# Perceiver layer on eight cores: first stage reordered around unit 0's cast, the key projection and the context transfer

## The chip, the cores and the metric

The kernel runs on 8 cores of one Trainium2 chip, each on its own four of 32 batches, with no traffic between cores. The metric is the device time in microseconds of the slowest core. Every time below comes from runs of the kernel before the change and from one profiled execution of it.

## The reference, cut to what matters

One layer of a perceiver: cross attention, an attention block with an MLP, and a routed expert layer, each on a layernormed input and added to x. The change lies in the cross attention, the first stage:

```python
x = x + xattn(_layernorm(x), ctx_512, ctx_512, Wq, bq, Wk, bk, Wv, bv)

def xattn(query, key, value, Wq, bq, Wk, bk, Wv, bv):
    q = jnp.einsum('bld,de->ble', query, Wq) + bq
    k = jnp.einsum('bld,de->ble', key, Wk) + bk
    v = jnp.einsum('bld,de->ble', value, Wv) + bv
    attn = jax.nn.softmax(jnp.einsum('bqe,bke->bqk', q, k), axis=-1)
    return jnp.einsum('bqk,bke->bqe', attn, v)
```

x is 32 x 64 x 512, the context 32 x 512 x 256, all float32.

## The kernel before, in words

A core holds 256 tokens (4 batches of 64) as two tiles t = 0, 1 of 128 tokens, two batches each. All weights stream in as units of 128 x 1024 float32 (512 KB) in the order of `LOADED`: units 0 and 1 are Wq of the cross attention, 2 its transposed Wk, 3 its Wv, 4 and 5 the next block's Wq, 6 and 7 its Wk, 8 and 9 its Wv, and so on. A transfer puts a unit into one of eight slots of `stage` (`unit` in SyncE's program, L415). Then the unit is split in two so that full precision comes from three matmul products: the high half is a cast to fp32r (`highs`, L547 to L555, ScalarE), the low half is stage minus high (`low`, L403 to L406, on GpSimd for `POOL_UNITS`, else on VectorE). High halves count on the semaphore `hi_split`, low halves on `lo_dve` and `lo_pool`. A transposed activation is split in the same way: ScalarE casts it out of PSUM (`high_halves`, L556), VectorE subtracts (`low_halves`, L773).

The first stage: x is normalised (VectorE, with the inverse root on GpSimd), transposed by TensorE (L1124) and split; units 0 and 1 give the queries q (`stationary`, L1149). The keys are never formed: q times Wk transposed (unit 2) is a vector per token in the context's space, `aT`, and aT times the transposed context `ctxT` gives the scores (L1246). The part of the score that comes from the key's bias is a number per token, s0 = q times bk, made by 16 matmuls of two columns (`by_key_bias`, L1231) and added inside the softmax (L803 to L810). Then come the softmax (ScalarE, L587), the transposed probabilities, their product with the context (L1259), and the product with unit 3 (L1171), whose result plus x is x1. x1 of tile 0 and of tile 1 are normalised, transposed and split into `xT` again. The next block's query projection of tile 0 (units 4, 5), key projection of tile 0 (6, 7), query projection of tile 1, transposes of the queries of tile 0, and so on, follow on TensorE in this order.

Each engine runs its own program in the order in which it is written, and a wait at its head holds back all behind it. On ScalarE the casts of units stand between other steps: `highs(8)` (units 7 and 8) stands between `norm_high("x1", 0)` and `norm_high("x1", 1)`, the casts of the two tiles' transposed x1. Unit 8 is the first that reuses a slot of `stage`. All transfers go through SyncE's one queue in the order x, identity, units 0 and 1, columns, unit 2, `ctxT` (2 MB), unit 3, first half of the context (1 MB), constants, biases, second half (1 MB), units 4 to 7, `rows` (2 MB), unit 8, unit 9 and on.

## Time and profile before

| what | value |
|---|---|
| median of 3 runs | 172.05 us (172.0 to 172.47) |
| the profiled execution, its own time | 171.54 us |
| its span (first to last instruction, slowest core) | 169.7 us, cores from 167.7 to 169.7 us |
| TensorE busy | 157.8 us, 93% of the span |
| VectorE, ScalarE, GpSimd busy | 107.6, 68.6, 62.7 us |
| share of TensorE in the chain that ended last | 81% |
| moved from memory | 31.54 MB read |

Span times count from a core's first instruction. The profiled execution took 1.84 us more than its span, and half a microsecond less than the median of the runs. A row of the timeline reads: start, duration, engine, line, operation, tiles written and read, shapes, count, and in brackets how long the engine had been idle before it and what it waited for. "PEclk" is the share of full speed that TensorE's clock was granted.

### The profile page before, as it was taken

Reading aid. Unit: us, or ns where it says so; the run is one execution under the profiler, and the core shown is the slowest. Engines: PE = TensorE matmul, PEld = TensorE weight load, DVE = VectorE, ACT = ScalarE, POOL = GpSimd, SP = SyncE. Lnnn points to the kernel's source line nnn. Section 1 sums busy time; section 2 is a strip of 40 time slices with the busy share of each in tenths; the row PEclk is TensorE's granted clock in tenths of the full one; section 3 lists DMA queues with packets and bytes.
Section 4 is the critical chain, followed back from the end, with each engine's and each line's share of the span. In section 5 each row is a group of like instructions: output and inputs, shape, how many; then the busy total and the mean of one; then the engine's idle time right before and its main releaser. Section 6 shows DMA issues by size and latency. Waiting matters only on the chain.

```text
span 169.7 us, 2746 instructions; the slowest of 8 cores (167.7 to 169.7 us)
## 1 busy us (share of the span) xinstructions
PE 157.8 (93%) x1038; PEld 125.8 (74%) x1039; DVE 107.6 (63%) x245; ACT 68.6 (40%) x127; POOL 62.7 (37%) x61
## 2 busy tenths in 40 slices
PE   7859998989999999996989999999999999998992
PEld 2439963648888789963979988998888867876471
DVE  1549205547799998657557775789754527557942
ACT  3074234953634562832716766376602031000230
POOL 1455028099389784927480342360001010000000
PEclk9987999999999999999999999999999999999998
DMA  5899999999999996160331357399994000000003
GB/s 131 216 345 274 346 345 345 313 349 275 342 349 351 329 343 206 14 221 21 118 126 51 96 169 252 87 314 295 335 326 186 0 4 0 0 0 0 4 0 124
DMA packets 8380, 32.24 MB, mean 190 GB/s; under 512 B 1064, under 2 KB 1448, under 8 KB 7856
## 3 DMA queue, kind: packets, MB, share of 16 engines
q1 hardware_dynamic: 8368, 32.07, 58.6%
q8 instruction: 8, 0.13, 0.3%
q14 instruction: 4, 0.03, 0.1%
HBM read 31.54 MB, written 0.52 MB: 189 GB/s over the span
## 4 chain that ended last, share of the span: by engine, by line
PE 81%; DVE 5%; DMA 4%; ACT 4%; issue 2%; POOL 1%; SPq 1%; DVEq 0%; ACTq 0%; POOLq 0%
PE banks L1171 37%; PE banks L1149 18%; PE banks L1124 5%; PE banks L1362 4%; DMA stage<-in_weights 4%; PE banks L1514 2%; PE banks L1259 2%; PE banks L1535 1%; PE banks L1351 1%; PE banks L1500 1%; PE banks L1246 1%; PE banks L1429 1%; PE banks L1160 1%; PE banks L1231 1%; DVE area L771 1%
## 5 line engine op out<-in xcount | busy, mean ns | idle before, releaser
L406 POOL TENSOR_TENSOR ring<-stage,ring 128x1024 fp32r<-128x1024 f32 x18 | 43.7, 2432 | 31.7 <-ACT ring L554 31.6
L554 ACT CAST ring<-stage 128x1024 fp32r<-128x1024 f32 x31 | 31.8, 1057 | 10.5 <-DMA stage<-in_weights 10.5
L1171 PE MATMUL banks<-ring,xT 128*128 128x512 f32 x120 | 30.7, 400 | 0.0
L1171 PEld LDWEIGHTS banks<-ring,xT 128*128 128x128 f32 x120 | 21.7, 188 | 4.2
L1149 PEld LDWEIGHTS banks<-xT,ring 128*128 128x128 f32 x168 | 22.3, 205 | 3.0 <-ACT ring L554 2.7
L1149 PE MATMUL banks<-xT,ring 128*128 128x256 f32 x168 | 22.8, 296 | 1.9 <-ACT xT L561 1.9
L1171 PE MATMUL banks<-ring,gT 128*128 128x512 f32 x96 | 23.6, 394 | 0.0
L1171 PEld LDWEIGHTS banks<-ring,gT 128*128 128x128 f32 x96 | 17.5, 188 | 3.3
L406 DVE TENSOR_TENSOR ring<-stage,ring 128x1024 fp32r<-128x1024 f32 x13 | 17.2, 1343 | 0.8 <-ACT ring L554 0.7
L696 ACT ACTIVATE area<-banks,cols 128x256 f32<-128x256 f32 x16 | 6.7, 471 | 12.1 <-PE banks L1149 10.8
L778 DVE TENSOR_TENSOR xT<-banks,xT 128x256 fp32r<-128x256 f32 x16 | 5.9, 419 | 7.2 <-ACT xT L561 7.0
L1149 PE MATMUL banks<-qT,ring 128*128 128x256 f32 x72 | 9.4, 286 | 0.0
L1149 PEld LDWEIGHTS banks<-qT,ring 128*128 128x128 f32 x72 | 8.8, 191 | 0.2 <-issue 0.2
L1003 DVE CAST gT<-area 128x512 fp32r<-128x512 f32 x8 | 4.2, 528 | 6.2 <-ACT area L696 6.2
L473 POOL TENSOR_SCALAR var_eps_y<-mv_y 128x1 f32<-128x1 f32 x2 | 0.4, 217 | 20.3 <-DVE mv_y L752 20.3
L561 ACT CAST xT<-banks 128x256 fp32r<-128x256 f32 x16 | 5.1, 382 | 6.9 <-PE banks L1124 6.9
L721 ACT COPY area<-banks 128x320 f32<-128x320 f32 x2 | 0.9, 426 | 14.7 <-PE banks L1500 14.7
L1171 PE MATMUL banks<-ring,kT 128*128 128x512 f32 x24 | 6.1, 396 | 0.0
L1004 DVE TENSOR_TENSOR gT<-area,gT 128x512 fp32r<-128x512 f32 x8 | 5.5, 693 | 0.3
L1120 PE MATMUL banks<-idle 128*128 128x512 bf16 x11 | 4.4, 559 | 1.2 <-DVE idle L785 1.2
L1124 PE MATMUL banks<-cst,area 128*128 128x128 f32 x32 | 5.0, 279 | 0.5 <-DVE area L756 0.3
L1362 PE MATMUL banks<-xn,area 128*128 128x128 f32 x32 | 4.0, 280 | 1.4 <-ACT xn L664 1.4
(204 smaller groups left out, 253.3 us busy)
## 6 DMA issues: line engine op xcount, KB each, us to landing
stage<-in_weights SPq DMA_DIRECT2D x38, 512.0 KB, 10.6
area<-in_ctxT SPq DMA_DIRECT2D x1, 2048.0 KB, 15.2
area<-in_ctx SPq DMA_DIRECT2D x2, 1024.0 KB, 18.6
rows<-in_rows SPq DMA_DIRECT2D x1, 2048.0 KB, 26.5
rows<-in_weights SPq DMA_DIRECT2D x4, 512.0 KB, 9.4
area<-in_weights SPq DMA_DIRECT2D x2, 512.0 KB, 12.1
res<-in_x SPq DMA_DIRECT2D x2, 256.0 KB, 3.5
probs<-in_weights SPq DMA_DIRECT2D x1, 512.0 KB, 12.7
```

The costliest lines, as they stand in the source:

```text
L406: return eng.tensor_tensor(half(u, 1), stage[:, in_stage(u), :], half(u, 0).bitcast(fp32), ALU.subtract)
L554: act.copy(half(u, 0), stage[:, in_stage(u), :]).then_inc(hi_split, 1)
L561: act.copy(dst[:, 0, 2 * i:2 * i + 2, tile_cols(t)], split(bank(bk), DC)[:, 2 * i:2 * i + 2, :])\
L696: ins = act.activation(g32[:, u % 2, o, :], bank(H1_BANKS[u % 4])[:, o * TOK:(o + 1) * TOK], ACT.Gelu, bias=b1c[:, f:f + 1])
L778: dve.tensor_tensor(dst[:, 1, 2 * i:2 * i + 2, tile_cols(t)], split(bank(bk), DC)[:, 2 * i:2 * i + 2, :], dst[:, 0, 2 * i:2 * i + 2, tile_ ...
L1003: after(edge(dve.tensor_copy(gT[:, u % G_SLOTS, 0], g32[:, u % 2])))
L1004: dve.tensor_tensor(gT[:, u % G_SLOTS, 1], g32[:, u % 2], gT[:, u % G_SLOTS, 0].bitcast(fp32), ALU.subtract)\
L1120: pe.matmul(bank(bk), idle[:, 0:P], idle[:, :], start=True, stop=True)
L1124: ins = pe.transpose(bank(bk)[:, k * P:(k + 1) * P], in_(k), ident)
L1149: ins = pe.matmul(outs[o], half(u, w)[:, at:at + P], x[:, l, k, :], start=(done[o] == 0), stop=(done[o] == len(PARTS) * DC - 1))
L1171: ins = pe.matmul(out_, x(l, k), half(u, w)[:, k * D:(k + 1) * D], start=(first and k == 0 and n == 0), stop=(last and k == 1 and n == len ...
L1362: ins = pe.matmul(bank(H1_BANKS[u])[:, o * TOK + t * P:o * TOK + (t + 1) * P], native(U_W1[u])[:, at:at + P], raw_T[:, t, k, :], start=(k ...
```

## The change

Seven edits, all in the first stage. Line numbers of the kernel after the change are a few higher than before (554 becomes 563, 561 becomes 570, 406 becomes 409, 1149 becomes 1162, 1231 becomes 1243, 1246 becomes 1256, 1124 becomes 1137).

1. The high half of unit 0 is cast by VectorE, ahead of its low halves of x, and counts on a semaphore of its own; ScalarE begins with the casts of the transposed x.
2. The low half of the key bias (128 x 4) is made by GpSimd, between the low halves of units 0 and 2, where VectorE made it.
3. The bias matmuls leave the place ahead of the key projection. Those of tile 0 (8) stand behind it, those of tile 1 (8) behind the scores of both tiles. The key projection's result goes to banks 4 and 5.
4. The number abias is made in one VectorE instruction where it was two, and s0 stays in PSUM.
5. The transposed context comes in two transfers, one per tile, each row in two pieces of 4 KB, where it was one transfer with rows of 16 KB.
6. ScalarE casts the key bias ahead of unit 2.
7. ScalarE casts units 4 and 5 behind tile 0's attended vector, and unit 6 behind tile 1's; it was all three behind tile 0's.

```diff
--- before.py
+++ after.py
@@ -213,8 +213,7 @@
         o32 = aT[:, :].rearrange("p (t c) -> p t c", t=T)
         aT = aT[:, :].rearrange("p (c q) -> p c q", c=CC)
         minus_half = sb("minus_half", [P, 1])
-        s0 = sb("s0", [P, T])
-        amax = sb("amax", [P, T, 2])
+        amax = sb("amax", [P, T, 1])
         abias = sb("abias", [P, T])
         lsum = sb("lsum", [P, T])
         rl = sb("rl", [P, T])
@@ -264,7 +263,8 @@
         GATE_BANK = 0
         RAW_BANK = 1
         S0_BANKS = (3, 5)
-        XQ_BANKS, XK_BANKS = (0, 1, 6, 7), slice(0, 2)
+        s0_of = [banks[:, b, 2:3] for b in S0_BANKS]
+        XQ_BANKS, XK_BANKS = (0, 1, 6, 7), slice(4, 6)
         Q_BANKS, K_BANKS, V_BANKS = (0, 4), (1, 5), (6, 2)
         QT_BANKS, KT_BANKS = (7, 3), (0, 4)
         LOGIT_BANKS, FK_BANKS = QT_BANKS, K_BANKS
@@ -318,10 +318,10 @@
         in_x = [sem(f"in_x{t}") for t in range(T)]
         in_ident, in_const, in_cols, in_rows, in_bias = (
             sem(n) for n in ("in_ident", "in_const", "in_cols", "in_rows", "in_bias"))
-        in_ctx, in_ctxT = [sem(f"in_ctx{t}") for t in range(T)], sem("in_ctxT")
+        in_ctx, in_ctxT = ([sem(f"{n}{t}") for t in range(T)] for n in ("in_ctx", "in_ctxT"))
         in_unit = [sem(f"in_unit{s}") for s in range(STAGES)]
         in_native = sem("in_native")
-        hi_split = sem("hi_split")
+        first_high, hi_split = sem("first_high"), sem("hi_split")
         lo_dve, lo_pool = sem("lo_dve"), sem("lo_pool")
         unit_mm = sem("unit_mm")
         tile0_mm = sem("tile0_mm")
@@ -367,7 +367,10 @@
 
         def wait_high(eng, u):
 
-            eng.wait_ge(hi_split, len(split_upto(u)))
+            if u == U_XQ:
+                eng.wait_ge(first_high, 1)
+            else:
+                eng.wait_ge(hi_split, len(split_upto(u)) - 1)
 
         def wait_unit(eng, u):
 
@@ -428,7 +431,10 @@
             unit(1)
             sp.dma_start(cols[:, :], d["cols"]).then_inc(in_cols, 16)
             unit(2)
-            sp.dma_start(area[:, HALF:2 * HALF], d["ctxT"]).then_inc(in_ctxT, 16)
+            for t in range(T):
+                mine = slice(t * BPT, (t + 1) * BPT)
+                sp.dma_start(ctxT[:, :, mine, :], d["ctxT"].rearrange("p (c b k) -> p c b k", c=CC, b=BC)[:, :, mine, :])\
+                    .then_inc(in_ctxT[t], 16)
             unit(3)
             for t in range(T):
                 part = slice(t * HALF // T, (t + 1) * HALF // T)
@@ -500,6 +506,9 @@
             pool.wait_ge(pool_chain, v)
             for t in range(T):
                 rsqrt("x", t)
+            lows(0)
+            pool.wait_ge(vec_high, 1)
+            pool.tensor_tensor(bk_pair[:, :, 1], col["x_bk"], bk_pair[:, :, 0].bitcast(fp32), ALU.subtract).then_inc(vec_pairs, 1)
             lows(3)
             quads()
             lows(4)
@@ -546,7 +555,7 @@
 
             def highs(upto):
 
-                upto = split_upto(min(upto, U_GATHERED - 1))
+                upto = split_upto(min(upto, U_GATHERED - 1))[1:]
                 for u in upto[done[0]:]:
                     wait_unit(act, u)
                     if freed_by(u) >= 0:
@@ -564,12 +573,12 @@
             def norm_high(n, t):
                 high_halves(xT, t, XT_BANKS[n][t], xT_mm, XT_NTH[n] * T + t + 1, xT_hi)
 
-            highs(0)
             norm_high("x", 0)
             norm_high("x", 1)
-            highs(2)
+            highs(1)
             act.wait_ge(in_cols, 16)
             act.copy(bk_pair[:, :, 0], col["x_bk"]).then_inc(vec_high, 1)
+            highs(2)
             for u in range(2):
 
                 act.wait_ge(unit_mm, U_XQ + u + 1)
@@ -614,9 +623,10 @@
             attended_copy(0)
             probs_copy(1)
             attended_high(0)
-            highs(6)
+            highs(5)
             attended_copy(1)
             attended_high(1)
+            highs(6)
             norm_high("x1", 0)
             highs(8)
             norm_high("x1", 1)
@@ -788,27 +798,30 @@
                 stats("x", t, res[:, t, :])
             for t in range(T):
                 norm("x", t, xn[:, t, :], res[:, t, :])
+            wait_unit(dve, U_XQ)
+            dve.tensor_copy(half(U_XQ, 0), stage[:, in_stage(U_XQ), :]).then_inc(first_high, 1)
             norm_low("x", 0)
             norm_low("x", 1)
             lows(2)
-            dve.wait_ge(vec_high, 1)
-            dve.tensor_tensor(bk_pair[:, :, 1], col["x_bk"], bk_pair[:, :, 0].bitcast(fp32), ALU.subtract).then_inc(vec_pairs, 1)
             for f in range(DC):
                 dve.wait_ge(qT_hi, f + 1)
                 dve.scalar_tensor_tensor(qT[:, 1, f, :], q_bank(f),
                                          col["x_bq"][:, f:f + 1], qT[:, 0, f, :].bitcast(fp32),
                                          ALU.add, ALU.subtract).then_inc(qT_lo, 1)
-            dve.wait_ge(s0_mm, 1)
             for t in range(T):
-                dve.tensor_reduce(s0[:, t:t + 1], bank(S0_BANKS[t])[:, 0:2], AX, ALU.add).then_inc(s0_ready, 1)
-            dve.wait_ge(s0_ready, T)
-            for t in range(T):
-
+
+                if t == 0:
+                    dve.wait_ge(s0_mm, 1)
+                    dve.tensor_reduce(s0_of[0], bank(S0_BANKS[0])[:, 0:2], AX, ALU.add).then_inc(s0_ready, 1)
                 dve.wait_ge(sc_mm, t + 1)
-                after(edge(dve.tensor_reduce(amax[:, t, 0:1], bank(6 + t), AX, ALU.max)))
-                after(edge(dve.tensor_tensor(amax[:, t, 1:2], amax[:, t, 0:1], s0[:, t:t + 1], ALU.add)))
-                dve.tensor_tensor(abias[:, t:t + 1], s0[:, t:t + 1], amax[:, t, 1:2], ALU.subtract)\
-                    .then_inc(abias_ready, 1)
+                max_done = edge(dve.tensor_reduce(amax[:, t, 0:1], bank(6 + t), AX, ALU.max))
+                if t == 1:
+                    dve.wait_ge(s0_mm, 2)
+                    dve.tensor_reduce(s0_of[1], bank(S0_BANKS[1])[:, 0:2], AX, ALU.add).then_inc(s0_ready, 1)
+                after(max_done)
+                dve.wait_ge(s0_ready, t + 1)
+                dve.scalar_tensor_tensor(abias[:, t:t + 1], amax[:, t, 0:1], s0_of[t], s0_of[t],
+                                         ALU.add, ALU.subtract, reverse1=True).then_inc(abias_ready, 1)
             for t in range(T):
                 dve.wait_ge(probs_ready, t + 1)
                 dve.reciprocal(rl[:, t:t + 1], lsum[:, t:t + 1]).then_inc(rl_ready, 1)
@@ -1223,29 +1236,27 @@
                 stationary(U_XQ + u, [q_bank(2 * u + o) for o in range(2)], xT, both_ready("x") if u == 0 else lambda l, k: None,
                            BY_PART if u == 0 else BY_OUTPUT)
 
-            def by_key_bias(chunks):
-
-                for t in range(T):
-                    for k in chunks:
-                        for l in range(2):
-                            ins = pe.matmul(bank(S0_BANKS[t])[:, 0:2], qT[:, l, k, tile_cols(t)], bk_pair[:, k, :],
-                                            start=(k == 0 and l == 0), stop=(k == DC - 1 and l == 1))
-                return ins
-
+            def by_key_bias(t):
+
+                for k in range(DC):
+                    for l in range(2):
+                        ins = pe.matmul(bank(S0_BANKS[t])[:, 0:2], qT[:, l, k, tile_cols(t)], bk_pair[:, k, :],
+                                        start=(k == 0 and l == 0), stop=(k == DC - 1 and l == 1))
+                ins.then_inc(s0_mm, 1)
+
+            stationary(U_XK, [banks[:, XK_BANKS][:, o, 0:TOK] for o in range(2)], qT, lambda l, k: pe.wait_ge((qT_hi, qT_lo)[l], k + 1), BY_INPUT)
             pe.wait_ge(vec_pairs, 1)
-            pe.wait_ge(qT_lo, 2)
-            by_key_bias(range(2))
-            stationary(U_XK, [banks[:, XK_BANKS][:, o, 0:TOK] for o in range(2)], qT, lambda l, k: pe.wait_ge((qT_hi, qT_lo)[l], k + 1), BY_INPUT)
-            by_key_bias(range(2, DC)).then_inc(s0_mm, 1)
-            pe.wait_ge(in_ctxT, 16)
+            by_key_bias(0)
             pe.wait_ge(aT_ready, 1)
             for t in range(T):
+                pe.wait_ge(in_ctxT[t], 16)
                 for k in range(CC):
                     for bt in range(BPT):
                         b = t * BPT + bt
                         ins = pe.matmul(bank(6 + t)[bt * NQ:(bt + 1) * NQ, :], aT[:, k, b * NQ:(b + 1) * NQ], ctxT[:, k, b, :],
                                         start=(k == 0), stop=(k == CC - 1))
                 ins.then_inc(sc_mm, 1)
+            by_key_bias(1)
 
             def probs_transposes(t):
                 pe.wait_ge(probs_ready, t + 1)
```

ScalarE's start, as its program stands before (xT is the transposed x, ring holds the split units; the wait is in brackets):

```order
L554 ACT_TABLE_LOAD
L554 CAST ring<-stage 128x1024 [waits in_unit0]
L561 CAST xT<-banks 128x2x128 [waits xT_mm]
L561 CAST xT<-banks 128x2x128
L561 CAST xT<-banks 128x2x128 [waits xT_mm]
L561 CAST xT<-banks 128x2x128
L554 CAST ring<-stage 128x1024 [waits in_unit1]
L554 CAST ring<-stage 128x1024 [waits in_unit2]
```

and VectorE's start in the changed kernel, where unit 0's cast now stands:

```order
L766 TENSOR_SCALAR xn<-res,mv_x,rstd_x 128x512 [waits rstd_ready_x] x2
L802 CAST ring<-stage 128x1024 [waits in_unit0]
L788 TENSOR_TENSOR xT<-banks,xT 128x2x128 [waits xT_hi]
L788 TENSOR_TENSOR xT<-banks,xT 128x2x128
L788 TENSOR_TENSOR xT<-banks,xT 128x2x128 [waits xT_hi]
L788 TENSOR_TENSOR xT<-banks,xT 128x2x128
L409 TENSOR_TENSOR ring<-stage,ring 128x1024 [waits hi_split]
```

Unit 0's cast has left ScalarE's head, so the four casts of xT no longer stand behind its wait for the transfer; on VectorE it is ahead of the four low halves of xT.

TensorE from the query projection to the first transposed probabilities, before and then now:

```order
L1149 MATMUL banks<-xT,ring 128x256 x48
L1231 MATMUL banks<-bk_pair,qT 128x2 x8
L1149 MATMUL banks<-qT,ring 128x256 x24
L1231 MATMUL banks<-bk_pair,qT 128x2 x8
L1246 MATMUL banks<-area,aT 64x512 x8
L1124 MATMUL banks<-cst,probs 128x128 x4
```

```order
L1162 MATMUL banks<-xT,ring 128x256 x48
L1162 MATMUL banks<-qT,ring 128x256 x24
L1243 MATMUL banks<-bk_pair,qT 128x2 x8
L1256 MATMUL banks<-area,aT 64x512 x8
L1243 MATMUL banks<-bk_pair,qT 128x2 x8
L1137 MATMUL banks<-cst,probs 128x128 x4
```

The first group of eight bias matmuls moved from ahead of the key projection to behind it, the second from ahead of the scores to behind them.

ScalarE from unit 6 to unit 9 in the changed kernel (the first row is tile 1's attended vector, the waits in_unit0 and in_unit1 beside unit_mm are those of units 8 and 9, which reuse the slots):

```order
L607 ACTIVATE aT<-banks,rl 128x256 [waits rl_ready,pv_mm]
L611 CAST oT<-banks 128x2x128 [waits oT_mm]
L563 CAST ring<-stage 128x1024 [waits in_unit6]
L570 CAST xT<-banks 128x2x128 [waits xT_mm]
L570 CAST xT<-banks 128x2x128
L563 CAST ring<-stage 128x1024 [waits in_unit7]
L563 CAST ring<-stage 128x1024 [waits unit_mm,in_unit0]
L570 CAST xT<-banks 128x2x128 [waits xT_mm]
L570 CAST xT<-banks 128x2x128
L563 CAST ring<-stage 128x1024 [waits unit_mm,in_unit1]
```

Unit 6 moved behind the first two rows; the cast of unit 8 still stands ahead of the casts of tile 1's transposed x1, as it did before.

## Rows read from the trace of the kernel before

**Rows 1.** The page's head; granted clock and GB/s in 40 slices of 4.24 us, slowest core.
```profile
span 169.7 us, 2746 instructions; the slowest of 8 cores (167.7 to 169.7 us)
...
PEclk9987999999999999999999999999999999999998
...
GB/s 131 216 345 274 346 345 345 313 349 275 342 349 351 329 343 206 14 221 21 118 126 51 96 169 252 87 314 295 335 326 186 0 4 0 0 0 0 4 0 124
```

**Rows 2.** The view of all cores: span and mean granted clock.
```profile
core 0: 169.7 us, clock 0.986
core 1: 167.7 us, clock 0.996
core 2: 168.8 us, clock 0.997
...
core 4: 169.2 us, clock 0.990
```

**Rows 3.** Timeline of TensorE, core 0, 8 to 24 us.
```profile
11.28 7.50 PE L1149 MATMUL banks<-xT,ring 128*128 128x256 f32 x48 [1.93 <-ACT xT L561]
18.61 0.95 PE L1231 MATMUL banks<-bk_pair,qT 128*128 128x2 f32 x8
19.43 3.12 PE L1149 MATMUL banks<-qT,ring 128*128 128x256 f32 x24
...
23.31 1.08 PE L1246 MATMUL banks<-area,aT 128*64 128x512 f32 x4
```

**Rows 4.** Timeline of TensorE, core 2, 8 to 27 us.
```profile
10.73 5.99 PE L1149 MATMUL banks<-xT,ring 128*128 128x256 f32 x48 [1.49 <-ACT xT L561]
16.73 1.02 PE L1231 MATMUL banks<-bk_pair,qT 128*128 128x2 f32 x8
17.61 3.12 PE L1149 MATMUL banks<-qT,ring 128*128 128x256 f32 x24
...
21.50 3.65 PE L1246 MATMUL banks<-area,aT 128*64 128x512 f32 x16
...
25.80 0.66 PE L1124 MATMUL banks<-cst,probs 128*128 128x128 f32 x4 [0.65 <-ACT probs L587]
```

**Rows 5.** Timelines of ScalarE and GpSimd, core 0, from 9 us: unit 0's halves.
```profile
9.27 1.04 ACT L554 CAST ring<-stage 128x1024 fp32r<-128x1024 f32 x1 [7.27 <-DMA stage<-in_weights]
10.39 2.36 POOL L406 TENSOR_TENSOR ring<-stage,ring 128x1024 fp32r<-128x1024 f32 x1 [3.20 <-ACT ring L554]
```

**Rows 6.** Core 0, windows of 1 us: TensorE busy and count, granted clock, DMA share, GB/s.
```profile
12.00:13.00 1.00, 1.00 (x6) 0.50 1.15 336
13.00:14.00 1.00, 1.00 (x7) 0.50 1.19 229
```

**Rows 7.** Groups of instructions by line on VectorE: count | busy us, mean ns | idle before.
```profile
L1003 DVE CAST gT<-area 128x512 fp32r<-128x512 f32 x8 | 4.2, 528 | 6.2 <-ACT area L696 6.2
L795 DVE TENSOR_TENSOR bk_pair<-cols,bk_pair 128x4 fp32r<-128x4 f32 x1 | 2.4, 2356 | 0.1
L809 DVE TENSOR_TENSOR amax<-amax,s 128x1 f32<-128x1 f32 x2 | 0.6, 324 | 0.1
```

**Rows 8.** Timeline of core 0: ScalarE casts unit 8; TensorE transposes tile 0's queries.
```profile
43.17 1.06 ACT L554 CAST ring<-stage 128x1024 fp32r<-128x1024 f32 x1 [2.87 <-DMA stage<-in_weights]
...
49.01 0.60 PE L1124 MATMUL banks<-cst,area 128*128 128x128 f32 x4
```

**Rows 9.** The same two places on core 1.
```profile
42.53 1.05 ACT L554 CAST ring<-stage 128x1024 fp32r<-128x1024 f32 x1 [4.18 <-DMA stage<-in_weights]
...
47.09 0.60 PE L1124 MATMUL banks<-cst,area 128*128 128x128 f32 x4
```

**Rows 10.** The same two places on core 2, and TensorE's wait between them.
```profile
43.63 1.05 ACT L554 CAST ring<-stage 128x1024 fp32r<-128x1024 f32 x1 [5.00 <-DMA stage<-in_weights]
45.09 3.28 PE L1171 MATMUL banks<-ring,xT 128*128 128x512 f32 x12 [0.32 <-ACT xT L561]
48.21 0.60 PE L1124 MATMUL banks<-cst,area 128*128 128x128 f32 x4
```

**Rows 11.** DMA issues: count, KB each, median us from issue to landing.
```profile
area<-in_ctxT SPq DMA_DIRECT2D x1, 2048.0 KB, 15.2
```

## The prediction

> **What bounds the kernel now.** I read four views in this order: the page's head, all cores, the timeline of TensorE in the first 50 us of the slowest core and of a faster one, and last ScalarE's row for unit 8 on three cores.
>
> The slowest core has a span of 169.7 us, and the execution took 171.54 us, 1.84 us more. The page's clock row is full everywhere but in two early slices and the last [rows 1]. The cores are not alike: cores 0 and 4 show a lower mean clock and are the slow ones, cores 1 and 2 show a higher one, and still differ by 1.1 us from each other [rows 2]. So at least two things set a core's time.
>
> The first is the early clock. On core 0 TensorE idles 1.93 us before the query projection, and its 48 matmuls take 7.50 us [rows 3]; the granted clock there is 0.50 of full speed, 1.2 GHz [rows 6]. On core 2 it idles 1.49 us and the same 48 take 5.99 us [rows 4]. The lower clock costs 1.5 us. What TensorE waits for is ScalarE, whose first work is the cast of unit 0, and that had waited 7.27 us for its transfer; only then come the casts of the transposed x [rows 5].
>
> The second is found by asking when each core reaches one fixed place, the transposes of tile 0's queries. Core 0 is there at 49.01, core 1 at 47.09, core 2 at 48.21 us [rows 8 to 10]. From there to the end of the span all take the same: 169.7 - 49.01 = 120.7, 167.7 - 47.09 = 120.6, 168.8 - 48.21 = 120.6 us. So all difference between cores arises before this place, and **what this change does to the time is what it does to the moment at which the last core gets here**.
>
> On core 2 that moment does not come from TensorE's own work. ScalarE waited 5.00 us for unit 8's transfer, cast it at 43.63 us, and only behind that cast could it cast tile 1's x1, for which TensorE then waited 0.32 us at 45.09 us and ran twelve matmuls in a slow 3.28 us [rows 10]. Core 1 has the same, at 42.53 us [rows 9]. From the start of unit 8's cast to the place it is 48.21 - 43.63 = 4.58 us on core 2 and 47.09 - 42.53 = 4.56 us on core 1. Equal to 0.02 us, while the start itself differs by 1.1 us: both cores are bound by the landing of unit 8. On core 0 it is 49.01 - 43.17 = 5.84 us [rows 8]: this one is bound by its own late start, and has 5.84 - 4.58 = 1.26 us to win before unit 8 binds it as well.
>
> Unit 8's landing itself comes from the queue, which has moved at about 345 GB/s in nearly every slice from 8.5 us on [rows 1]. By the order and sizes in SyncE's program it is behind 11.6 MB of other transfers, whatever the engines do.
>
> **The change part by part,** first on the path through the engines ("path A"), then on unit 8's ("path B").
>
> Unit 0's cast on VectorE. No row has this cast of 1024 columns there; the cast of 512 takes 528 ns [rows 7], so I take 1.06 us, ScalarE's own 1.04 being next to it [rows 5]. The four casts of xT are now done before the transfer lands, so TensorE starts 1.06 + 0.1 us behind the start of unit 0's cast at 9.27 us [rows 5] instead of 2.01 us: at 10.4 and not 11.28 us. The gain is 0.9 us, but a part is lost at once. The third product needs unit 0's low half, which GpSimd makes from 10.39 for 2.36 us [rows 5], no sooner than before. TensorE is there after 16 matmuls of 0.125 us (5.99 us for 48, [rows 4]), at 12.4, and waits to 12.8 us. Net 0.5 us.
>
> The clock. The idle time before the projection shrinks from 1.93 to about 1.1 us, below the 1.49 us that core 2 had without a fall. I take it that the clock stays up on every core: 1.5 us on cores 0 and 4, none on the others.
>
> Bias matmuls ahead of the key projection. On core 2 the projection starts 17.61 - 16.73 = 0.88 us after them [rows 4]. That goes. The key bias' low half took VectorE 2.36 us [rows 7], in a pile-up with GpSimd's own work, and held back VectorE's low halves of q; it moves to GpSimd, into a wait. That the key projection doesn't now wait for the low halves of q instead depends on this edit, and the first twelve matmuls (1.5 us) cover the two that come last.
>
> The eight for tile 0 between projection and scores take the place of the eight that were there: nothing. The eight for tile 1 stand between tile 1's scores and the transposed probabilities. Before, TensorE waited 0.65 us there [rows 4], from the scores' start it was 25.80 - 21.50 = 4.30 us. Now it is 3.65 + 0.93 = 4.6 us, so the 0.3 to 0.4 us that VectorE saves by one instruction less (324 ns, [rows 7]) is covered, and 0.3 us is lost.
>
> Path A in sum: 0.5 + 0.9 - 0.3 = 1.1 us sooner on every core, 2.6 us on those whose clock fell. ScalarE, 1.1 us sooner, may come to wait for units 4 to 6 as it does for 8; unit 6 is put behind tile 1's attended vector, which it then can't hold. I cost this at nothing, since path A has that much in reserve against B. Issuing ctxT twice costs SyncE some half a microsecond in a queue with far more than that outstanding.
>
> Path B. Unit 8's cast is still ahead of tile 1's casts on ScalarE, and no byte ahead of it in the queue is removed. What can change is the rate of ctxT, 2 MB that land 15.2 us after their issue [rows 11]: it is served in the slice with 274 GB/s, the neighbour has 346 [rows 1], and the low window of core 0 has 229 [rows 6]. In rows of 4 KB it could run at 346, which wins back that slice's shortfall, 4.24 x (346 - 274) / 346 = 0.9 us. Or it could run at 229 all through: 2.1 MB take 9.2 us and not 6.1, and less the 0.9 us lost already that is 2.2 us longer. I take 0.1 us sooner, since the units, whose rows are 4 KB, move at the ordinary 345.
>
> **The sum.** A core reaches the place at the later of A and B. Core 0: A 49.01 - 2.6 = 46.4, B 43.17 + 4.58 - 0.1 = 47.65 us. Core 1: A at most 47.09 - 1.1 = 46.0, B 47.0. Core 2: A at most 47.1, B 48.1. Core 4 has a fallen clock as core 0 has, and a shorter span [rows 2]. So unit 8 binds every core, core 0 wins 1.3 us of its 2.6, cores 1 and 2 win next to nothing, and the slowest is now core 2: 48.1 + 120.6 = 168.7 us of span. Against 169.7 that is 1.0 us less, 170.5 us on the profiled execution's own time. That one was 0.5 us under the median of the runs, so against the median of 172.05 I say **171.0 us**. Most of what the edits save on the engines is swallowed by the wait for unit 8.
>
> **The rivals.**
>
> *Slower, through the queue.* ctxT in four times as many rows is served less well, and unit 8, which binds every core, lands later by as much. It decides from the point at which unit 8 lands later by more than the 0.9 us that the slowest core wins; at 229 GB/s it is 2.2 us, and the time is 172.05 - 0.9 + 2.2 = 173.3 us. For it speaks the spread of rates just named; against it that the units' rows are as short and fast. The Trainium skill (DMA: Bandwidth & Descriptors, rules for kernel authors) asks to coalesce many small transfers into one large one, and says that two transfers to disjoint halves only share the same engines. By that rule the split buys no bandwidth and costs another fixed part. The trace shows one ctxT transfer alone, so nothing here confirms it yet.
>
> *The gain comes whole.* ctxT and so unit 8 come 0.9 us sooner: 172.05 - 0.9 - 0.9 = 170.2 us. Beyond that, if unit 8 came by 2 us sooner, path A would bind, with 172.05 - 2.6 = 169.4 us.
>
> *No difference.* In the runs that are not profiled, the slowest core may be one that unit 8 binds already (core 2 was only 0.9 us behind core 0 [rows 2]), with its landing as late as before: 171.8 us. The same comes out if the clock falls at another place: TensorE, 1.1 us ahead but held by units 4 to 8, idles more between 30 and 45 us. A fall costs 1.5 us on path A, 0.4 us beyond its reserve against B, which gives 171.5 us.
>
> **How the numbers follow.** A measurement of this kernel can tell about 0.3% from no change, 0.5 us. My forecast has a chance of 0.50, the whole gain 0.10, no difference 0.28, slower 0.12. Faster is therefore 0.60. The range leaves out the far ends of the second and of the slower case: 170.2 to 172.4 us, with 170.5 to 171.5 for the forecast alone.
>
> **What would show it.** Right: TensorE starts the query projection 1.1 to 1.2 us behind unit 0's landing, with an idle time near 1.1 us and full clock on all cores; no bias matmul ahead of the key projection; scores about 1.3 us sooner on core 2 and 2.8 on core 0; ScalarE waits longer for unit 8; and on every core 4.6 us from the start of unit 8's cast to the transposes of tile 0's queries, then 120.6 us to the end. Wrong: a clock that still falls; a distance from unit 8's cast to that place of more than 4.7 us on the slowest core, which would mean that path A binds; unit 8 landing more than 0.5 us sooner or later than 42.5 to 43.6 us; or a stretch behind the place that is no longer 120.6 us.

## The result and the profile after

The changed kernel takes **176.76 us** (median of 10 runs, 175.36 at the least) against 172.26 us for the kernel before, measured beside it (10 runs). The ratio is 1.0223, with a 95% interval of 1.0179 to 1.0267: slower by 2.2%, where 0.6% faster was forecast. (Executions in which a whole die ran at a lower clock are left out of the ratios here and below, though not of the medians; where too few were left there is no interval.)

The view of all cores: span and mean granted clock, to hold against [rows 2].
```profile
core 0: 169.1 us, clock 1.000
core 1: 174.5 us, clock 0.988
core 2: 173.3 us, clock 0.986
core 3: 174.9 us, clock 0.990
```
Core 3 is now the slowest, 5.2 us above the slowest of before. Core 0 alone is as fast as before. So the cores differ by 5.8 us where they differed by 2.0, and again the question is where.

Timeline of TensorE on core 3, 9 to 24 us (start, duration, engine, line, operation, tiles, count, and in brackets the idle time before it with what ended it); it answers to [rows 3, 4].
```profile
9.56 2.30 PE L1162 MATMUL banks<-xT,ring 128*128 128x256 f32 x16 [0.53 <-DVE ring L802]
12.03 4.10 PE L1162 MATMUL banks<-xT,ring 128*128 128x256 f32 x32 [0.18 <-POOL ring L409]
15.97 3.04 PE L1162 MATMUL banks<-qT,ring 128*128 128x256 f32 x24
...
19.73 1.94 PE L1256 MATMUL banks<-area,aT 128*64 128x512 f32 x8
22.05 1.94 PE L1256 MATMUL banks<-area,aT 128*64 128x512 f32 x8 [0.38 <-DMA area<-in_ctxT]
```
The first stage went as meant, and better: the scores begin at 19.66 to 20.27 us on all eight cores, where they began at 21.06 to 23.31. But on cores 1 and 3 tile 1's scores now wait for their half of ctxT, 0.94 and 0.38 us. Unit 3 behind it is late too (22.70 us on the mean of eight cores, where it was 20.63), and ScalarE casts it ahead of the softmax: on cores 1, 3, 4 and 7 it is 5.3 to 7.6 us from the scores to the transposed probabilities, and 4.5 to 4.6 on the others. The edge that the engines gained meets transfers that are late.

ScalarE's cast of unit 8 and the transposes of tile 0's queries, core 3 and then core 0, to hold against [rows 8 to 10].
```profile
47.47 1.05 ACT L563 CAST ring<-stage 128x1024 fp32r<-128x1024 f32 x1 [7.15 <-DMA stage<-in_weights]
...
52.08 0.60 PE L1137 MATMUL banks<-cst,area 128*128 128x128 f32 x4
```
```profile
41.77 1.05 ACT L563 CAST ring<-stage 128x1024 fp32r<-128x1024 f32 x1 [4.54 <-DMA stage<-in_weights]
...
46.38 0.60 PE L1137 MATMUL banks<-cst,area 128*128 128x128 f32 x4
```
On both it is 4.61 us from the cast to the place, so unit 8 binds them. But it lands at 47.44 us on core 3 and at 41.75 on core 0, and on the mean of eight cores at 45.44 instead of 42.95. The means are of one profiled execution each. That is the first loss: the place is reached 3.07 us later on the slowest core (52.08 against 49.01).

The second is behind the place: 174.9 - 52.08 = 122.8 us, where it was 120.6 to 120.8 us on every core. It is 122.7 to 122.9 us on six cores; core 2 has 124.1, with a clock that falls at 59 us, and core 6 has 121.4, with TensorE at the lower clock up to 52 us. Timeline of VectorE and GpSimd behind the place, first of the kernel before (core 1), then of the changed one (core 0).
```profile
47.64 0.57 POOL L475 TENSOR_TENSOR rstd_k<-var_eps_k,minus_half 128x1 f32<-128x1 f32 x1
...
48.32 0.75 DVE L771 SCALAR_TENSOR_TENSOR area<-banks,rstd_k,rows 128x512 f32<-128x512 f32 x1 [0.28 <-POOL rstd_k L475]
...
51.23 0.19 DVE L884 TENSOR_TENSOR pm<-probe,cst 128x32 f32<-128x32 f32 x1
...
51.40 2.41 POOL L406 TENSOR_TENSOR ring<-stage,ring 128x1024 fp32r<-128x1024 f32 x1
```
```profile
46.89 0.57 POOL L481 TENSOR_TENSOR rstd_k<-var_eps_k,minus_half 128x1 f32<-128x1 f32 x1
...
47.97 0.75 DVE L781 SCALAR_TENSOR_TENSOR area<-banks,rstd_k,rows 128x512 f32<-128x512 f32 x1 [0.67 <-POOL rstd_k L481]
...
50.64 2.41 POOL L409 TENSOR_TENSOR ring<-stage,ring 128x1024 fp32r<-128x1024 f32 x1
50.88 2.21 DVE L897 TENSOR_TENSOR pm<-probe,cst 128x32 f32<-128x32 f32 x1
...
54.60 0.65 PE L1137 MATMUL banks<-cst,area 128*128 128x128 f32 x4 [1.42 <-DVE area L781]
```
The key normalisation starts 0.51 us behind the end of rstd_k and not 0.11. With that, VectorE's small mask product pm (128x32) falls 0.24 us behind the start of GpSimd's low half of unit 12, where it was 0.17 us ahead of it. It then ends with GpSimd's instruction: 2.21 us for what took 0.19. TensorE then waits 1.42 us for the normalisation that VectorE makes behind it. The same 2.2 us stand on all eight cores. The Trainium skill (SBUF — State Buffer, SBUF: two separate sides) says that a VectorE instruction with two inputs in SBUF and a GpSimd instruction that reads SBUF share a port pair, which the first takes for its whole length. The trace agrees for these two, with 0.24 us of order deciding over 2 us. Not every such overlap costs: on core 0 before, GpSimd's rstd_q (128x1) ran from 52.49 to 53.05 us, and pm began at 52.85 and took 0.19 us.

3.07 + 2.12 us are the 5.2 us. Three questions went to the chip: what delays unit 8 (theory Q, the split of ctxT; rival E, the engines' new order), whether the lost race is what costs behind the place, and why it is lost (theory R, by the position of VectorE's instructions), and what the engines' gain is worth without both.

### The profile page after: what moved, and what is told of

It reads as the page before. It is cut to its first block, busy times and chain, and to the rows that moved or that the text cites. A ratio compares the mean times of both kernels' runs of the same rounds, so it can differ in the third digit from the quotient of the medians.

```text
span 174.9 us, 2746 instructions; the slowest of 8 cores (169.1 to 174.9 us)
## 1 busy us (share of the span) xinstructions
PE 159.8 (91%) x1039; PEld 125.2 (72%) x1039; DVE 107.9 (62%) x243; ACT 67.8 (39%) x126; POOL 64.2 (37%) x62
## 4 chain that ended last, share of the span: by engine, by line
PE 48%; DMA 15%; DVE 14%; SPq 11%; issue 5%; POOL 2%; ACT 2%; DVEq 0%; ACTq 0%; POOLq 0%
PE banks L1184 24%; DMA stage<-in_weights 15%; PE banks L1162 8%; SPq L449 4%; PE banks L1373 4%; DVE area L781 3%; SPq L425 3%; PE banks L1137 2%; PE banks L1525 2%; DVE banks L775 2%; PE banks L1546 1%; PE banks L1362 1%; PE banks L1511 1%; SPq L436 1%; PE banks L1440 1%
## 5 line engine op out<-in xcount | busy, mean ns | idle before, releaser
L563 ACT CAST ring<-stage 128x1024 fp32r<-128x1024 f32 x30 | 30.9, 1057 | 15.3 <-DMA stage<-in_weights 15.3
L1184 PE MATMUL banks<-ring,xT 128*128 128x512 f32 x120 | 31.6, 405 | 0.9 <-ACT xT L570 0.9
L1162 PEld LDWEIGHTS banks<-xT,ring 128*128 128x128 f32 x168 | 20.9, 191 | 2.1 <-DVE ring L802 1.4
L1162 PE MATMUL banks<-xT,ring 128*128 128x256 f32 x168 | 21.7, 285 | 0.7 <-DVE ring L802 0.5
L1173 PE MATMUL banks<-bias,quad_of 128*128 128x512 f32 x12 | 5.6, 482 | 1.0 <-DVE bias L845 1.0
L1137 PEld LDWEIGHTS banks<-cst,area 128*128 128x128 f32 x32 | 3.7, 143 | 3.6 <-DVE area L781 2.6
```

What stands on the lines that cost most here:

```text
L563: act.copy(half(u, 0), stage[:, in_stage(u), :]).then_inc(hi_split, 1)
L1137: ins = pe.transpose(bank(bk)[:, k * P:(k + 1) * P], in_(k), ident)
L1162: ins = pe.matmul(outs[o], half(u, w)[:, at:at + P], x[:, l, k, :], start=(done[o] == 0), stop=(done[o] == len(PARTS) * DC - 1))
L1173: pe.matmul(out_, quad_of[:, q, :], bias[:, at:at + D], start=first, stop=False)
L1184: ins = pe.matmul(out_, x(l, k), half(u, w)[:, k * D:(k + 1) * D], start=(first and k == 0 and n == 0), stop=(last and k == 1 and n == len ...
```

## The experiments

Each ratio is to the kernel before, run beside it, with its 95% interval. The spread of single runs is large here (171.6 to 174.2 us for the kernel before in the first group), so each verdict rests on the eight cores' landings and stretches too, which come from one profiled execution of each kernel.

**1. The kernel before with ctxT split, nothing else.**
```diff
-            sp.dma_start(area[:, HALF:2 * HALF], d["ctxT"]).then_inc(in_ctxT, 16)
+            for t in range(T):
+                mine = slice(t * BPT, (t + 1) * BPT)
+                sp.dma_start(ctxT[:, :, mine, :], d["ctxT"].rearrange("p (c b k) -> p c b k", c=CC, b=BC)[:, :, mine, :])\
+                    .then_inc(in_ctxT[t], 16)
```


> The kernel before, with ctxT alone split into two transfers in rows of 4 KB; nothing on the engines is moved. Theory Q (the queue serves the split ctxT less well, and all that is behind it is late): unit 8 lands 1.5 to 4 us later than 42.4 to 43.7 us on most cores, on the cores where it does the 16 queues' packets between 12 and 22 us are slower, and the time is 1.5 to 4 us longer, some 174 to 176 us, although VectorE's mask product (pm) still takes 0.2 us. Theory E (the loss comes from the engines' reordering and the landings follow from when buffers come free): unit 8 lands where it did, 172.3 us, ratio 0.997 to 1.003.

Measured 176.35 us, 1.0175 (1.0068 to 1.0282). Unit 8 lands at 44.13 to 48.02 us, 45.54 on the mean; pm takes 0.19 us and the stretch behind the place is 120.6 us on every core. This is what Q says: with the split alone unit 8 is as late as with the whole change (45.44). Whether the new order would delay it as well (E) is settled by runs 5 to 8 below.

**2. The changed kernel with ctxT whole again** (the diff above, backwards).

> The changed kernel with ctxT in one transfer of 16 KB rows again. Theory Q: unit 8 lands at 42.4 to 43.7 us again, on every core the transposes of tile 0's queries begin 4.6 us behind unit 8's cast, near 47.1 to 48.2 us; theory R (a lost race: VectorE's mask product with two inputs in SBUF now starts behind GpSimd's low half of unit 12 and takes 2.2 us instead of 0.2) leaves the stretch from that place to the end at 122.7 us instead of 120.6, so the time is 172.3 - 0.9 + 2.1 = 173.5 us, ratio 1.004 to 1.010. Theory E: landings still late, as in the changed kernel, 176.8 us. If neither Q nor R holds, 171 us.

175.48 us, 1.0168 (1.0088 to 1.0248), more than expected. The stretch behind the place is 121.3 to 124.0 us and pm takes 2.2 us on every core, as R says. Unit 8 lands at 44.72 us on the mean, 0.8 sooner than in run 1 on the same chip, but later than the 42.4 to 43.7 us expected. Executions and chips differ in this: the nine kernels with one ctxT transfer had means from 42.95 to 44.72 us.

**3. The same with one instruction more on VectorE; 4. the changed kernel with it.**
```diff
             dve.memset(idle[:, :], 0.0).then_inc(idle_ready, 1)
+            dve.memset(pad[:, 0:1], 0.0)
```


> As the run before, with one small memset more at the start of VectorE's program, so that all its later instructions stand one place further back, as they do in the kernel before. Theory R with its cause in the instruction's position: tile 0's key normalisation starts 0.1 us behind rstd_k again and not 0.5, the mask product is ahead of GpSimd's low half and takes 0.2 us, the stretch behind the transposes of tile 0's queries is 120.6 us, and the time is 2.1 us below the run before, near 171.3 us (ratio 0.992 to 0.997). If the 0.4 us come from something else, the time stays at the run before's.

> The changed kernel with the same memset added, ctxT still in two transfers. Theory R: 2.1 us less than the changed kernel, 174.6 us, ratio 1.012 to 1.017, with unit 8 as late as in the changed kernel (44.5 to 47.5 us). If Q and R are the whole loss, the loss of this run is Q's alone, less what the engines' edits give.

Run 3 gave 171.98 and 172.83 us at best (near 171.3 was expected) and has no interval; run 4 gave 176.01 us, 1.0158 (1.0061 to 1.0255), where 174.6 us and 1.012 to 1.017 were expected. In both the key normalisation starts 0.11 us behind rstd_k again, pm takes 0.19 us and the stretch is 120.6 us, on seven of eight cores. So a useless memset takes 2.2 us out of the stretch. The eighth (core 6 in both) had a clock that fell just there; it lost the race in another way, with 2.3 us for pm. Timeline of run 3, core 0:
```profile
54.42 0.19 DVE L896 TENSOR_TENSOR pm<-probe,cst 128x32 f32<-128x32 f32 x1
...
54.58 2.42 POOL L410 TENSOR_TENSOR ring<-stage,ring 128x1024 fp32r<-128x1024 f32 x1
```

**5. The kernel before with one instruction less on VectorE, given to GpSimd.**
```diff
-            dve.memset(idle[:, :], 0.0).then_inc(idle_ready, 1)
...
+            pool.memset(idle[:, :], 0.0).then_inc(idle_ready, 1)
```


> The kernel before, with the memset of the idle tile given to GpSimd, so that VectorE's program is one instruction shorter and all its later ones stand one place nearer to the start, as in the changed kernel. Nothing else is moved. Theory R with its cause in the instruction's position: tile 0's key normalisation starts 0.5 us behind rstd_k instead of 0.1 on every core, the mask product falls behind GpSimd's low half and takes 2.2 us, the stretch behind the transposes of tile 0's queries is 122.8 us, and the time is 2.1 us longer than before, near 174.4 us, ratio 1.010 to 1.014. If the position means nothing: ratio 0.998 to 1.002 and 120.6 us.

175.85 us at best, where 174.4 was expected, without an interval. Timeline of core 0:
```profile
48.53 0.57 POOL L475 TENSOR_TENSOR rstd_k<-var_eps_k,minus_half 128x1 f32<-128x1 f32 x1
...
49.60 0.75 DVE L772 SCALAR_TENSOR_TENSOR area<-banks,rstd_k,rows 128x512 f32<-128x512 f32 x1 [0.67 <-POOL rstd_k L475]
...
52.28 2.42 POOL L406 TENSOR_TENSOR ring<-stage,ring 128x1024 fp32r<-128x1024 f32 x1
52.52 2.23 DVE L884 TENSOR_TENSOR pm<-probe,cst 128x32 f32<-128x32 f32 x1
```
pm takes 2.2 us on all eight cores. So the race is lost in the kernel before as well, by taking one instruction from the front of VectorE's program.

**6. The kernel before with unit 8's cast later on ScalarE.**
```diff
             norm_high("x1", 0)
-            highs(8)
+            highs(7)
             norm_high("x1", 1)
```


> The kernel before, with unit 8's cast on ScalarE behind the casts of tile 1's x1 instead of ahead of them; transfers are as before. The prediction's path B (unit 8's landing, through ScalarE's order, sets when tile 0's queries are transposed): the transposes no longer stand 4.6 us behind unit 8's landing but come up to 1.5 us sooner on cores whose TensorE was held by it, and the time falls by 0.3 to 1.2 us (slowest cores are those whose clock fell, where path A binds). If unit 8 is needed on TensorE ahead of the transposes in any case: no difference, within 0.3 us. Its unit 8 landings are those of the kernel before on this chip, to hold against the two runs that follow.

172.19 us, 0.9957 (0.9923 to 0.9991). From unit 8's landing to the place it is now 2.1 to 4.1 us instead of 4.6 and more. Path B was real, and one number takes it away.

**7 and 8. Two other layouts of ctxT.** In 7 the host lays ctxT out by tile, and each transfer has 128 rows of 8 KB; in 8 each tile's megabyte is contiguous and still written in rows of 4 KB.

> The changed kernel with the added memset, and ctxT laid out by tile, so that the two transfers are 128 rows of 8 KB each instead of 256 of 4 KB. If short rows are what the queue serves less well: unit 8 lands within 0.7 us of its time in the run with one ctxT transfer (43.2 to 45.4 us), and the time is near that run's, 172 to 173.5 us. If it is two transfers in place of one as such: as late as with 4 KB rows (44.0 to 47.9 us), 174.5 us.

> The changed kernel with the added memset, and ctxT laid out so that each tile's half is one contiguous megabyte in device memory, while the rows written stay at 4 KB. If the step of 16 KB between the rows read is what slows them: unit 8 lands as with one transfer, 172 to 173.5 us. If it is the number of rows written (256 for each tile): as late as in the changed kernel, 174.5 us.

The memset was not in these two: only its tile was declared. Both lost the race accordingly (pm 2.2 us) and took 1.0129 (1.0069 to 1.0188) and 1.0151 (1.0100 to 1.0203). Unit 3 landed at 20.69 and 20.56 us on the mean, unit 8 at 43.85 and 44.32: no trace of the late landing with either. On the same chip the kernels with the old order of the engines and one transfer had 44.34 (run 5) and 44.27 (run 6). So the new order, which 7 and 8 have, does not delay unit 8, and E falls. Also, where these expectations say that the split reads its 4 KB pieces 16 KB apart, it is 8 KB: each piece is followed by the other tile's.

**9 to 11. The race taken out by order, and the three layouts on one chip.** 9 is the changed kernel with
```diff
             rsqrt("q", 1)
+            pool.wait_ge(pm_ready, 1)
             lows(12)
```
10 has the contiguous layout with it, 11 the rows of 8 KB.

> The changed kernel with one wait more: GpSimd makes unit 12's low half only behind tile 0's mask product. VectorE's instructions stand as in the changed kernel, so its key normalisation still starts 0.5 us behind rstd_k. Theory R (the 2.0 us are the two engines' overlap, not the 0.4 us of delay): the product takes 0.2 us again, the stretch behind the transposes of tile 0's queries is 120.6 to 121.1 us, and the time is 1.7 to 2.1 us below the changed kernel's. ctxT is in rows of 4 KB that are read 16 KB apart: unit 3 lands at 21.5 to 23 us, 1 us or more later than in the kernel before. If the delay itself is what costs: 122.8 us still.

> As the run before, but each tile's half of ctxT is one contiguous megabyte in device memory, written in the same rows of 4 KB. If the step of 16 KB between the rows read is the cause of the late landings: packets of 4 KB take 0.20 us between 12 and 20 us and not 0.22 to 0.28, unit 3 lands at 20.5 to 21.1 us and unit 8 1 us sooner than in the run before, and so does the time fall by 1 us against it. If the number of rows is the cause, or the chip of the earlier runs: no difference from the run before in unit 3's landing.

> As the run before the last, but ctxT is laid out by tile, so each transfer has 128 rows of 8 KB, still read 16 KB apart. If the step of 16 KB alone is the cause, this one is late too (unit 3 at 21.5 us or later); if it is short rows read at that step, it lands as the contiguous one does, 20.5 to 21.1 us. The earlier run with this layout had 20.7 us on another chip, so I expect the second.

| | ratio (95%) | GB/s, 12 to 20 us | unit 3 lands | unit 8 lands |
|---|---|---|---|---|
| 9: 4 KB pieces, 8 KB apart | 1.0114 (1.0060 to 1.0168) | 292 | 21.77 | 45.76 |
| 10: contiguous, 4 KB rows | 1.0043 (0.9983 to 1.0102) | 331 | 20.30 | 43.25 |
| 11: rows of 8 KB | 0.9998 (0.9934 to 1.0062) | 319 | 20.19 | 43.27 |

(The last three columns are means of the eight cores. The profiled execution of run 9 took 176.07 us, above the six that its ratio rests on, 173.26 to 175.75, so its landings may lie at the late end.) Windows of core 2, in runs 9, 10 and 11: TensorE busy, weight loads, VectorE, ScalarE and GpSimd busy with counts, granted clock, DMA share, GB/s.
```profile
12.00:20.00 8.00, 8.00 (x68) 7.69 (x68) 2.61 (x6) 2.92 (x7) 3.11 (x2) 1.00 0.99 284
```
```profile
12.00:20.00 8.00, 8.00 (x68) 7.70 (x69) 2.67 (x6) 3.33 (x7) 3.21 (x2) 1.00 1.03 326
```
```profile
12.00:20.00 8.00, 7.82 (x67) 7.69 (x66) 3.08 (x5) 3.42 (x7) 3.80 (x3) 1.00 1.00 311
```
The queue is as busy in all three, and moves less in run 9. A packet of 4 KB takes 0.23 us there on the mean of the eight cores, and 0.20 in run 10. So it isn't two transfers in place of one, nor rows of 4 KB as such (run 10 writes as many), but 4 KB read with a gap behind each. All profiles bear this out: unit 8 lands at 45.44 to 45.76 us on the mean in the four kernels with such pieces (the changed one, runs 1, 4 and 9), and at 42.95 to 44.72 in the fourteen without. The size is less sure: 2.5 us between runs 9 and 10, but 0.8 between runs 1 and 2 and 1.3 between runs 4 and 3, on their chip. Of the 2.5 us, 1.5 are there by unit 3; where the other 1.0 us arises behind it no run separates. In time, too, the intervals of runs 9 and 10 overlap. The race: pm takes 0.19 us on all eight cores in all three, though in run 9 VectorE is still late by its 0.4 us (timeline of core 0):
```profile
48.34 0.57 POOL L481 TENSOR_TENSOR rstd_k<-var_eps_k,minus_half 128x1 f32<-128x1 f32 x1
...
49.42 0.75 DVE L782 SCALAR_TENSOR_TENSOR area<-banks,rstd_k,rows 128x512 f32<-128x512 f32 x1 [0.68 <-POOL rstd_k L481]
...
52.33 0.19 DVE L898 TENSOR_TENSOR pm<-probe,cst 128x32 f32<-128x32 f32 x1
...
52.61 2.40 POOL L409 TENSOR_TENSOR ring<-stage,ring 128x1024 fp32r<-128x1024 f32 x1 [0.48 <-DVE pm L898]
```
The stretch is 120.7 to 121.0 us on all cores of run 9. The 2 us were the overlap, and the 0.4 us themselves cost next to nothing.

**12 to 16. What the engines' edits are worth.** 12 and 15 are one kernel: the changed one with ctxT whole, run 9's wait and run 6's later unit 8. 13 is the same without run 6's edit, 14 the kernel before with the two moves alone, 16 is 15 with rows of 8 KB.

> The changed kernel with ctxT in one transfer, GpSimd's low half of unit 12 behind the mask product, and unit 8's cast behind tile 1's x1: both losses and path B are taken away, and the edits on the engines stay. If the prediction's path A is right, the place (transposes of tile 0's queries) is reached at 45.5 to 46.5 us where units 3 to 6 don't hold it, and the time is 1 to 2 us below the kernel before, 170.5 to 171.5 us. If the transfers of units 4 to 6 bind as unit 8 did, the gain is 0.5 us or less against before with the same move of unit 8, 171.5 to 172.2 us.

> The changed kernel with ctxT in one transfer and GpSimd's low half of unit 12 behind the mask product; unit 8's cast stays ahead of tile 1's x1. Both losses are gone, path B binds. If a clock that falls at 46 to 50 us on one to three cores, behind the wait for unit 8, is what takes the rest: those cores show 6.0 us from unit 8's landing to the transposes of tile 0's queries and the others 4.6 us, and the time is 172.3 us, ratio 0.997 to 1.003. If the prediction had been right but for the two losses: 171.3 us, ratio 0.994.

> The kernel before with two moves alone: unit 8's cast behind tile 1's x1, and GpSimd's low half of unit 12 behind the mask product. None of the change's edits. Path A binds it: the clock falls at 9 to 20 us on two to three cores. I expect 172.0 us, ratio 0.995 to 0.998, as the run with unit 8's move alone had.

> The changed kernel's edits on the engines with the same two moves and one ctxT transfer, a second measurement on the chip of the run before. If the engine edits are worth what path A says, ratio 0.990 to 0.994, 1 us below the run before; if they are worth nothing, no difference between the two.

> As the run before, with ctxT laid out by tile and in two transfers of 8 KB rows. The split frees tile 0's scores from tile 1's half, but the scores begin at 20 us, behind both halves' landing on most cores or within 1 us of it, so I expect no difference from the run before, within 0.4 us, and if there is one, up to 0.5 us less by transfers that end sooner.

Run 12 gave 171.81 us, **0.9929 (0.9871 to 0.9987)**; run 15, on another chip, 172.17 us, 0.9953 (0.9917 to 0.9990), less than the 0.990 to 0.994 expected. The kernel before with unit 8's cast later alone had 0.9957 (run 6). Run 13 gave 173.05 us, 1.0010 (0.9975 to 1.0045): with both losses gone the change is worth nothing that shows, not the 1 us of the forecast. Runs 14 and 16 have no ratio (medians 174.47 and 172.66 us). On cores 0 to 3, whose clock was nearly full in the three profiles of this chip, the place was reached at 47.2 us on the mean (run 14), 46.9 (run 15) and 45.9 (run 16). Run 14 also had no early fall of the clock on any core, where two or three were expected. That doesn't tell 14 and 15 apart, so what the engines' edits add to the two moves is left open.

Timeline of TensorE on run 13's slowest core (core 0), and its clock in windows:
```profile
46.38 4.69 PE L1182 MATMUL banks<-ring,xT 128*128 128x512 f32 x12 [2.39 <-ACT xT L568]
50.91 0.60 PE L1135 MATMUL banks<-cst,area 128*128 128x128 f32 x4
```
```profile
42.00:44.00 2.00, 1.99 (x11) 1.38 (x9) 0.78 (x2) 0.00 (x0) 0.77 (x2) 1.00 1.01 340
44.00:46.00 2.00, 0.00 (x0) 0.00 (x0) 0.00 (x0) 1.08 (x2) 0.00 (x0) 1.00 1.00 328
46.00:48.00 2.00, 1.62 (x4) 1.11 (x5) 1.39 (x3) 1.55 (x3) 1.96 (x1) 0.68 0.98 342
48.00:50.00 2.00, 2.00 (x6) 1.52 (x6) 1.89 (x5) 0.00 (x0) 0.65 (x2) 0.50 1.01 332
```
TensorE, early by the change, waits 2.39 us for tile 1's x1, which stands behind unit 8 on ScalarE. The clock falls to 0.50 (1.2 GHz), and the twelve matmuls take 4.69 us where they took 3.28 [rows 10]. This core needs 6.02 us from unit 8's landing to the place, and the seven others 4.6. The falls at 11 to 16 us, on three of eight cores before, are gone in the changed kernel; of the runs with its engines' order, run 2 has one, on core 1, where TensorE had idled 1.79 us. Instead one or two cores have a fall that begins between 46 and 51 us, behind unit 8, where nothing absorbs it: core 6 of the changed kernel, and one or two cores in each of runs 2 to 4, 7 to 11 and 13. None of the kernels with unit 8's cast moved back has one there (6, 12, 14 to 16), nor have the kernel before and run 5. Run 1, old order but late landing, has two.

## Why the prediction was wrong

- *The steps on the engines were right in direction, and a little small.* TensorE starts the query projection 0.77 us behind unit 0's landing, not 1.16: VectorE's cast of 128x1024 took 0.69 us, and the price of 1.06 us, made by doubling that of 512 columns, was 0.37 us too high. The clock stays at full there on all cores, no bias matmul stands ahead of the key projection, and the scores come 1.3 to 3.5 us sooner.
- *"I take 0.1 us sooner, since the units, whose rows are 4 KB, move at the ordinary 345" is the step that failed first.* A unit's rows of 4 KB are read without gaps; ctxT's pieces have a gap of 4 KB behind each. Unit 8 came 2.5 us later on the mean of eight cores and 4.9 us on core 3 (47.44 against 42.51), of which the spread between executions without such pieces, 1.8 us, may have made a part. The slower rival had the mechanism and its end of 2.2 us, but the wrong reason for its size: neither the number of rows nor two transfers costs anything that shows in runs 10 and 11. The rule of the Trainium skill (DMA: Bandwidth & Descriptors, rules for kernel authors) to coalesce gave the right direction for this kernel, though that row speaks of halves of the partitions, and the two transfers of run 11 cost nothing that could be measured.
- *"From there to the end of the span all take the same", 120.6 us, was a sound row and a false constant.* It held a race that was won by 0.17 us. No term asked whether that distance survives an edit elsewhere. It cost 2.1 us on the slowest core, and 2.2 us of pm on every core. That the stretch might change was named among the signs, and no rival carried it. The pattern was there to be seen in the kernel before, on all eight cores. The 2.36 us of [rows 7] for a product of 128x4 with both inputs in SBUF, which the prediction calls a pile-up, end with a low half that GpSimd began 0.05 us sooner (core 0):
```profile
13.86 2.39 POOL L406 TENSOR_TENSOR ring<-stage,ring 128x1024 fp32r<-128x1024 f32 x1 [1.11 <-ACT ring L554]
13.91 2.36 DVE L795 TENSOR_TENSOR bk_pair<-cols,bk_pair 128x4 fp32r<-128x4 f32 x1
```
  The change took this one away and made another.
- *Binding by unit 8 was right* (4.6 us from landing to place on seven of eight cores after the change, core 6 having 5.9, and run 6). But the head start of path A was not merely swallowed. It became idle time, and on some cores the clock fell in it, for 1.2 to 1.6 us behind the landing. The rival of no difference had this with 0.4 us, as it set the fall on path A and not behind unit 8.

The sum against it: with the gain used up (run 13) the kernel stands at 1.001; with ctxT's pieces it is 1.0114 (run 9); the race adds 2.1 of 172.3 us, 0.012. That is 1.024, where 1.0223 was measured. So close a fit is partly luck, since run 9's ratio alone is open by 0.005 either way, and run 4 (pieces, no race on seven cores) has 1.0158 in its place.

## What to carry to other kernels

Where many cores show one constant stretch, look in it for two instructions of engines that block each other and start within some tenths of a microsecond, before taking the stretch as fixed; put the short one first by a wait, since a position in the program holds only until the next edit. When a transfer is split, see how its pieces lie on the side that is read: here 4 KB with a gap behind each came late, and 8 KB with a gap, or a contiguous megabyte, did not. And work that is made earlier ahead of a late transfer may come back as a lower clock behind it, so move what stands behind the transfer in the same edit.

## What was not expected of the hardware

The change leaves VectorE with one instruction fewer ahead of tile 0's key normalisation (59 in its trace for 60, waits counted; three computing ones go, one cast and one wait come). The normalisation then starts 0.40 us late on all eight cores. It is on time again when a memset is put back (runs 3 and 4), and late in the kernel before when one is taken away (run 5). The next such delay in the changed kernel, 0.37 us, stands 128 VectorE instructions further on. That looks like the edge of a block of instructions being fetched, and in the kernel before it would have fallen on a wait that was long anyway; the trace doesn't show fetching, so this cause is argued and not shown. The Trainium skill (Runtime: NRT & Kernel Launch, Instruction fetch mechanics) speaks of refills in blocks of 256 instructions whose cost is "mostly hidden"; here delays 128 instructions apart were visible, and the first decided a race worth 2 us.
